# High and low parts of queries and keys: the low part by an accumulating matmul, the placement by DMA

### What does this kernel compute?

```python
def _L0_attn_ref(x, Wq, Wk, Wv, Wo):          # 16 heads of 16, 4 KV heads
    scale = HEAD_DIM ** (-0.5)
    q = (x @ Wq).reshape(B, S, N_KV, GROUP, HEAD_DIM)
    k = (x @ Wk).reshape(B, S, N_KV, HEAD_DIM)
    v = (x @ Wv).reshape(B, S, N_KV, HEAD_DIM)
    scores = jnp.einsum('bqkgd,bskd->bkgqs', q, k) * scale
    scores = jnp.where(causal, jnp.finfo(scores.dtype).min, scores)
    attn = jax.nn.softmax(scores, axis=-1)
    out = jnp.einsum('bkgqs,bskd->bqkgd', attn, v).reshape(B, S, N_EMBD)
    return out @ Wo
...
x = L0_attn_x                                  # (2, 512, 256), float32
xn = _layernorm(x, axis=-1)
x = x + _L0_attn_ref(xn, ...) + _L0_ffn_ref(xn, ...)   # MoE: 16 experts, 4 of them a token, hidden 448
xn = _layernorm(x, axis=-1)
x = x + _L1_attn_ref(xn, ...) + _L1_ffn_ref(xn, ...)   # linear attention; MoE: 8 experts, 2 a token, hidden 128, and a shared one
return x
```

### What was edited?

The low part is made in the bank of the projection: TensorE adds the product of minus the identity (for queries minus the identity divided by the scale) and the high part, with `start=False`, and ScalarE copies what is left. High and low parts stay in `k_parts` and `q_parts`, in the order of the projection, and DMAs within SBUF put them on their partitions: 12 for ka, 3 from ka to kup, 24 for qa. The rows of ones and zeros are filled by ScalarE and GpSimd. VectorE's low parts, the selection matrices, the 48 selection matmuls and 24 copies are gone. The layout of qa, ka and kup goes by steps of 32 partitions instead of 64. The store of the normed rows is issued after the first expert's weights instead of after the third's. The loads of wo0, wq1, wkv1 and wo1 are issued after the placements; the waits for the new transfers stand at the first score, the first probability and the first value product. Queries use banks 5, 6, 1 and 2. The negated row maxima come back by one DMA a group instead of two.

```diff
-        with ExitStack() as placing:
-            hl = placing.enter_context(nc.sbuf_tensor("hl", [P, 2, 2, S], F32R))
-            sel = placing.enter_context(nc.sbuf_tensor("sel", [P, 16, P], F32R))
+        with ExitStack() as splitting:
+            q_parts = splitting.enter_context(nc.sbuf_tensor("q_parts", [P, CC, 2, NTOK], F32R))
...
+        with ExitStack() as splitting:
+            k_parts = splitting.enter_context(nc.sbuf_tensor("k_parts", [P, 2, NTOK], F32R))
...
+        minus = sb("minus", [P, 2, P], F32R)
...
-            for dst, name in ((wq0, "wq0"), (wk0[:], "wk0"), (wv0[:], "wv0"), (wo0, "wo0")):
+            for dst, name in ((wq0, "wq0"), (wk0[:], "wk0"), (wv0[:], "wv0")):
                 sp.dma_start(dst, a[name].rearrange(chunked, p=P)).then_inc(w_in0, 16)
-            for dst, name in ((wq1, "wq1"), (wkv1, "wkv1"), (wo1, "wo1")):
-                sp.dma_start(dst[:], a[name].rearrange(chunked, p=P)).then_inc(w_in1, 16)
 
             def load_expert(m, e, slot):
                 sp.dma_start(m.wug[:, slot], m.wug_dram[e]).then_inc(m.w_loaded, 16)
                 sp.dma_start(m.wd[:, slot], m.wd_dram[e]).then_inc(m.w_loaded, 16)
-
-            def first_experts(m):
-                for e in range(m.ring):
-                    if e:
-                        sp.wait_ge(m.w_loaded, 32 * e)
-                    load_expert(m, e, e)
 
             def store_xn(m, n):
 
@@ -436,10 +438,36 @@
                     sp.wait_ge(m.y_ps, used)
                     load_expert(m, e, e % m.ring)
 
-            first_experts(m0)
+            def place_queries(pair):
+
+                for r, w in ((0, 0), (1, 0), (2, 1)):
+                    at = 32 * (pair % 4)
+                    sp.dma_start(qa[32 * r:32 * r + 32, pair, :].bitcast(F32), q_parts[at:at + 32, pair // 4, w, :].bitcast(F32)
+                                 ).then_inc(q_in[0 if pair < 2 else 1], 16)
+
+            load_expert(m0, 0, 0)
             store_xn(m0, 0)
-            sp.wait_ge(qk_in, 4 * NB)
-            sp.dma_start(kup[64:P].bitcast(F32), ka[0:64].bitcast(F32)).then_inc(kup_ready, 16)
+            for e in range(1, m0.ring):
+                sp.wait_ge(m0.w_loaded, 32 * e)
+                load_expert(m0, e, e)
+            sp.wait_ge(filled, KV)
+            sp.wait_ge(lo_ready, NB)
+            for kv in range(KV):
+                for r, w in ((0, 0), (1, 1), (2, 0)):
+                    sp.dma_start(ka[32 * r:32 * r + HD, kv, :].bitcast(F32), k_parts[HD * kv:HD * (kv + 1), w, :].bitcast(F32)
+                                 ).then_inc(keys_in, 16)
+            sp.wait_ge(lo_ready, 2 * NB)
+            for pair in range(4):
+                place_queries(pair)
+            sp.wait_ge(cleared, 1)
+            sp.wait_ge(keys_in, K_IN)
+            for r in range(3):
+                sp.dma_start(kup[32 * r + HD:32 * r + 2 * HD].bitcast(F32), ka[32 * r:32 * r + HD].bitcast(F32)).then_inc(keys_in, 16)
+            sp.wait_ge(lo_ready, NB + 2 * CC)
+            for pair in range(4, 8):
+                place_queries(pair)
+            for dst, name in ((wo0, "wo0"), (wq1[:], "wq1"), (wkv1[:], "wkv1"), (wo1[:], "wo1")):
+                sp.dma_start(dst, a[name].rearrange(chunked, p=P)).then_inc(w_in1, 16)
             other_experts(m0)
...
-            pool.memset(kup[0:64].bitcast(F32), 0.0).then_inc(kup_ready, 1)
+            pool.iota(one_at[:, 0, :], [[-1, 2], [-2, 2]], base=-96, channel_multiplier=1,
+                      allow_small_or_imprecise_dtypes=True).then_inc(pool_c, 1)
+            pool.memset(kup[:].bitcast(F32), 0.0).then_inc(cleared, 1)
...
-            pool.memset(code, -1000.0).then_inc(pool_c, 1)
             pool.wait_ge(pool_c, 6)
 
-            for n, (rows_of, step) in enumerate(((slice(0, 2), HD), (slice(2, 3), HD), (slice(0, 3, 2), 0), (slice(1, 2), 0))):
-
-                halves = 2 if n < 2 else 1
-                columns = code[:, n, :].rearrange("p (s r d) -> p s r d", s=2, r=4)[:, 0:halves, rows_of, :]
-                pool.iota(columns, [[step, halves], [0, columns.shape[2]], [1, HD]], base=0, channel_multiplier=0,
-                          allow_small_or_imprecise_dtypes=True).then_inc(const, 1)
...
+            pool.memset(vaug[:], 1.0).then_inc(cleared, 1)
+            pool.wait_ge(const, N_CONST)
+            pool.wait_ge(cleared, 2)
+            pool.memset(qa[96:P].bitcast(F32), 0.0).then_inc(cleared, 1)
...
-            def place_block(n):
-
-                for j in range(4):
-                    u = 4 * n + j
-                    act.wait_ge(sel_ps, u + 1)
-                    if n < NB:
-
-                        nc.scalar.activation(ka[:, j, n * S:(n + 1) * S], ps[:, 1 + u % 2, :], ACT.Identity,
-                                             bias=one_at[:, 2, 0:1]).then_inc(qk_in, 1)
-                    else:
-                        half, b = divmod(n - NB, NB)
-                        nc.scalar.copy(qa[:, 4 * half + j, b * S:(b + 1) * S], ps[:, 1 + u % 2, :]).then_inc(qk_in, 1)
-
+            def fill_ka(kv):
+
+                act.wait_ge(cleared, 1)
+                act.wait_ge(ones_ready, 1)
+                nc.scalar.activation(ka[:, kv, :], kup[:, kv, :].bitcast(F32), ACT.Identity, bias=one_at[:, 2, 0:1]).then_inc(filled, 1)
+
+            def fill_kup(kv):
+                nc.scalar.activation(kup[96:P, kv, :], kup[96:P, kv, :].bitcast(F32), ACT.Identity,
+                                     bias=one_at[96:P, 2, 1:2]).then_inc(filled, 1)
+
+            def high_part(n):
+                if n < NB:
+                    act.wait_ge(k_ps, n + 1)
+                    nc.scalar.copy(k_parts[0:KV * HD, 0, n * S:(n + 1) * S], ps[0:KV * HD, 1 + n, :]).then_inc(hi_ready, 1)
+                else:
+                    mm, b = divmod(n - NB, NB)
+                    act.wait_ge(q_ps, n - NB + 1)
+                    nc.scalar.activation(q_parts[:, mm, 0, b * S:(b + 1) * S], ps[:, Q_BANKS[n - NB], :], ACT.Copy,
+                                         scale=SCALE).then_inc(hi_ready, 1)
+
+            def low_part(n):
+                act.wait_ge(low_ps, n + 1)
+                if n < NB:
+                    nc.scalar.copy(k_parts[0:KV * HD, 1, n * S:(n + 1) * S], ps[0:KV * HD, 1 + n, :]).then_inc(lo_ready, 1)
+                else:
+                    mm, b = divmod(n - NB, NB)
+                    nc.scalar.activation(q_parts[:, mm, 1, b * S:(b + 1) * S], ps[:, Q_BANKS[n - NB], :], ACT.Copy,
+                                         scale=SCALE).then_inc(lo_ready, 1)
+
+            for kv in range(3):
+                fill_ka(kv)
             sqrt_var(0)
+            fill_ka(3)
+            act.wait_ge(const, N_CONST)
+            for w, factor in enumerate((1.0, 1.0 / SCALE)):
+                nc.scalar.activation(minus[:, w, :], ident[:], ACT.Copy, scale=-factor).then_inc(filled, 1)
             evacuate_xT(0)
             turn_logits(m0, 0)
+            for kv in range(KV):
+                fill_kup(kv)
+            high_part(0)
+            high_part(1)
+            low_part(0)
+            high_part(2)
+            low_part(1)
+            high_part(3)
+            low_part(2)
+            low_part(3)
             route_exp(m0)
-            act.wait_ge(sel_ready, 1)
-            for n in range(NB + 2 * CC):
-
-                at_least(act, sel_ps, 4 * (n - 1))
-                if n < NB:
-                    act.wait_ge(k_ps, n + 1)
-                    nc.scalar.copy(hl[0:KV * HD, n % 2, 0, :], ps[0:KV * HD, 1 + n, :]).then_inc(hi_ready, 1)
-                else:
-                    act.wait_ge(q_ps, n - NB + 1)
-                    nc.scalar.activation(hl[:, n % 2, 0, :], ps[:, (5 + n - NB) % 8, :], ACT.Copy, scale=SCALE).then_inc(hi_ready, 1)
-                if n:
-                    place_block(n - 1)
-            place_block(NB + 2 * CC - 1)
+            high_part(4)
+            low_part(4)
+            high_part(5)
+            low_part(5)
...
-                    for s in range(2):
-                        row = 64 * s + 3 * HD
-                        act.dma_start(qa[row:row + 2, 2 * kv:2 * kv + 2, b * S:(b + 1) * S].bitcast(F32),
-                                      nmax_dram[g, :, 8 * s:8 * (s + 1), :].rearrange("w (pair t) n -> w pair (t n)", pair=2)
-                                      ).then_inc(nmax_in, 16)
+                    act.dma_start(qa[96:100, 2 * kv:2 * kv + 2, b * S:(b + 1) * S].bitcast(F32),
+                                  nmax_dram[g].rearrange("w (s pair t) n -> (w s) pair (t n)", s=2, pair=2)).then_inc(nmax_in, 16)
...
+                    if n == 0:
+                        for some, count in zip(q_in, Q_IN):
+                            act.wait_ge(some, count)
...
+            dve.wait_ge(pool_c, 1)
+            link(nc.vector.tensor_scalar(one_at[:, 1, :], one_at[:, 0, :], 0.0, None, ALU.is_equal))
+            nc.vector.tensor_reduce(one_at[:, 2, 0:2], one_at[:, 1, :].rearrange("p (s w) -> p s w", s=2), AX.X, ALU.add
```

(122 more changed lines are left out.)

### What does the profiler show before the change?

One profiled execution on the slowest core, in us unless ns is written; L12 is line 12 of the kernel. 1 busy time (PEld: TensorE's weight loads), 2 busy tenths in 40 slices (PEclk: granted clock), 3 DMA queues, 4 the chain that ended last, 5 costly groups with the idle time before them and its releaser, 6 DMA issues.

```text
span 546.2 us, 7964 instructions
## 1 busy us (share of the span) xinstructions
PE 485.7 (89%) x2317; PEld 320.3 (59%) x2317; DVE 291.9 (53%) x915; ACT 184.8 (34%) x432; POOL 147.8 (27%) x170
## 2 busy tenths in 40 slices
PE   2997699999999999999999999999856999789960
PEld 2355367666666666666666666666445445768840
DVE  6957345544445455545545455433299555725535
ACT  1245222223324334334343343344530461114420
POOL 6002132232232223232322222121100002764550
PEclk9979899999999999999999999999868999899995
DMA  9660125144441444144143111100545400341227
GB/s 290 187 184 28 31 89 193 50 148 142 141 132 50 132 140 141 39 143 125 47 140 133 48 33 41 29 22 22 190 138 179 158 0 20 107 95 61 83 82 231
DMA packets 23079, 57.95 MB, mean 106 GB/s; under 512 B 4608, under 2 KB 11136, under 8 KB 22976
## 3 DMA queue, kind: packets, MB, share of 16 engines
q1 hardware_dynamic: 15840, 38.83, 21.9%
q0 software_dynamic: 6720, 18.36, 11.2%
q10 hardware_dynamic: 480, 0.26, 0.2%
HBM read 43.93 MB, written 12.45 MB: 103 GB/s over the span
## 4 chain that ended last, share of the span: by engine, by line
PE 80%; DVE 13%; issue 2%; DMA 2%; ACT 2%; POOL 0%; SPq 0%; DVEq 0%; POOLq 0%; ACTq 0%
PE ps L1250 26%; PE ps L1270 15%; DVE acc L888 4%; PE ps L1261 4%; PE ps L1313 4%; PE ps L1129 4%; PE ps L1284 4%; PE ps L1303 3%; PE ps L1366 3%; PE ps L1237 2%; PE ps L1143 2%; PE ps L1162 2%; PE ps L1177 1%; PE ps L1412 1%; PE ps L1358 1%
## 5 line engine op out<-in xcount | busy, mean ns | idle before, releaser
L1250 PE MATMUL ps<-m0wug,xgT 128*128 x376 | 159.6, 547 | 0.7 <-ACT xgT L573 0.7
L954 DVE CUSTOM_DVE_ANT_0 xT<-ps,mask_qk 128x128 f32<-128x128 f32 (+3 forms) x128 | 62.2, 486 | 84.8 <-PE ps L1284 84.7
L543 POOL DMA_INDIRECT m0y<-vf,m0dest x47 | 49.4, 1051 | 183.4 <-DVE vf L947 183.4
L654 ACT ACTIVATE pT<-ps 128x512 f32<-128x512 f32 (+3 forms) x128 | 56.0, 443 | 121.8 <-PE ps L1303 121.8
L1270 PE MATMUL ps<-m0wd,hT 112*128 x376 | 90.1, 382 | 0.0
L1250 PEld LDWEIGHTS ps<-m0wug,xgT 128*128 128x128 f32 x376 | 65.8, 191 | 39.7 <-issue 39.0
L1270 PEld LDWEIGHTS ps<-m0wd,hT 112*128 112x128 f32 x376 | 68.9, 190 | 13.5 <-issue 5.1
L529 POOL DMA_INDIRECT xg<-m0x,m0ids x47 | 45.7, 972 | 98.7 <-PE ps L1237 57.3
L632 ACT COPY hT<-ps 112x512 f32<-112x512 f32 x47 | 27.5, 586 | 51.1 <-PE ps L1261 50.6
L529 POOL DMA_INDIRECT later<-m1x,m1ids x23 | 21.9, 951 | 80.4 <-DVE m1ids L856 73.7
L947 DVE COPY vf<-ps 128x256 f32<-128x256 f32 x47 | 20.0, 425 | 43.9 <-PE ps L1270 43.9
(11 more groups left out here) (246 smaller groups left out, 663.5 us busy)
## 6 DMA issues: line engine op xcount, KB each, us to landing
m0wug<-in_wug SPq DMA_DIRECT2D x16, 896.0 KB, 4.9
m0wd<-in_wd SPq DMA_DIRECT2D x16, 448.0 KB, 6.5
m0wug<-m0y SPq DMA_DIRECT2D x8, 512.0 KB, 3.7
m0wug<-in_wug SPq DMA_DIRECT2D x1, 2048.0 KB, 9.2
pT<-m1y SPq DMA_DIRECT2D x8, 256.0 KB, 4.5
acc<-in_x SPq DMA_DIRECT2D x2, 512.0 KB, 4.1
m0x<-xn SPq DMA_DIRECT2D x1, 1024.0 KB, 8.5
kup<-ka SPq DMA_DIRECT2D x1, 1024.0 KB, 6.7
```

The lines of the kernel that those rows point to most:

```text
L543: pool.indirect_dma_start(out=m.y_dram, out_offset=bass.IndirectOffsetOnAxis(ap=m.dest[:, n:n + 1], axis=0), in_=ysb[:, n % YBUF, :], in_o ...
L654: nc.scalar.activation(pT[:, kb % 2, j, kb * P:S], ps[:, 1 + n % 2, kb * P:S], ACT.Exp).then_inc(p_sb, 1)
L954: nc.vector.tensor_tensor_reduce(xT[:, 0, 0:L], ps[:, 0, 0:L], mask_qk[:, S - L:S], 1.0, NEG, ALU.add, ALU.max, rowmax[:, g, i:i + 1]).the ...
L1250: last = mm_(ps[:, bank, 0:m.H], xgT[:, t % 2, c, :], m.wug[:, bass.ds(slot, 1), c, part, :].rearrange("p a n -> p (a n)"), start=c == 0, ...
```

### What were the times without the change?

| | |
|---|---|
| median of 3 runs | 548.51 us (548.15 to 548.64) |
| profiled execution, its own time | 548.17 us |
| its span in the trace | 546.2 us |
| mean granted TensorE clock | 0.956 |
| TensorE matmul busy | 485.7 us, 89% of the span |
| VectorE busy | 291.9 us, 53% |
| ScalarE busy | 184.8 us, 34% |
| GpSimd busy | 147.8 us, 27% |
| chain that ended last | PE 80%, DVE 13%, issue 2%, DMA 2%, ACT 2% |

### What did the forecast say?

The chain ahead of the loop bounds its start: removals of 8.9 us, 10.1 with the keys' low parts, less 1.1 us added, start it 9 us earlier, near 49.7 us. Forecast 539.5 us, range 534.5 to 545.5.

### Faster or slower?

Run time stayed within half a per cent, down by 0.43%.

| | before | changed |
|---|---|---|
| median | 548.49 us (20 runs, 546.77 to 550.92) | 546.58 us (20 runs, 544.83 to 549.06) |
| ratio to before | | 0.9957, 95% interval 0.9943 to 0.9972 |
| profiled execution, its own time | 548.17 us | 549.06 us |
| span of the trace | 546.2 us | 547.3 us |
| mean granted TensorE clock in it | 0.956 | 0.940 |

The changed kernel is faster by 0.43%, 1.9 us, though TensorE is busy for 11.5 us less. The forecast was 9 us, with 545.5 us as the upper end of its range.

The account below looks back on a forecast made before the run.

Parts of the forecast that it names:

- all added work: Ahead of the loop: eight fills on ScalarE and 39 transfers within SBUF, together taken off the gain at 1.1 us.
- ScalarE's fills: Ahead of the loop: four fills of ka and four of kup, mostly in ScalarE's idle time; part of the 1.1 us.
- a little: Layer norm at the head: the first three fills may delay its square root slightly; no size of its own.
- The low parts on VectorE: Ahead of the loop, removed: queries' low parts, 2.4 us for four, and keys' two at 0.6 us each.
- its idle time behind TensorE's selections: VectorE between 30 and 45 us: 6.35 us idle, of which 5 us go as token lists queue behind six single matmuls.
- the 16 selection matrices: Ahead of the loop, removed: 3.13 us, mostly beside TensorE's logits, so some 0.8 us gained.
- two more low parts: Ahead of the loop, removed: part of VectorE's low parts, priced at 1.20 us for two of the queries.
- the copy into vaug: Ahead of the loop: the wait for this copy goes, 0.7 us gained.
- kup would land late: Strongest counter-case: transfers at half pace, kup lands near 66 us, first score waits, kernel about 552 us; slower had chance 0.05.
- the gather of the first rows: Ahead of the loop: these gathers share the engines with the new transfers; covered only by the joint 1.1 us.
- The clock in the loop: After the loop's start: the rest follows 9 us earlier unless the granted clock dips elsewhere; no size given.

### Why was the prediction wrong?

The forecast was 539.5 us for a kernel that took 548.49 before and takes 546.58 us changed. Its direction was right; its size was off by a factor of nearly five.

**The main cause: a memset that the sum left out.** The prediction put all added work, ScalarE's fills and the transfers together, at 1.1 us. It named ScalarE's fills only. The memset of qa[96:128] on GpSimd, 6.92 us long, was put at nothing, without a reason. But while it runs, VectorE's tensor_scalar operations stand still. The normed rows, which all work ahead of the loop waits for, were ready at 20.11 us instead of 12.39, 7.7 us late. With the changed kernel's front repaired and its transfers kept, it took 540.70 us, 5.9 us less than the 546.58 us (the interval of that run is 2.2 us either way). The repair was: no memset of qa's rows on GpSimd, the square root ahead of the fills on ScalarE, and the small operation on VectorE that makes the ones moved behind the statistics. Timeline of the changed kernel:

```profile
7.32 3.23 ACT L612 ACTIVATE ka<-kup,one_at 128x1024 fp32r<-128x1024 f32 x3
...
9.16 6.92 POOL L534 MEMSET qa<- 32x8192 f32 x1
9.27 6.84 DVE L773 TENSOR_SCALAR rstd<-mv 128x8 f32<-128x8 f32 x1
10.56 1.28 ACT L575 ACT_TABLE_LOAD   x1
16.15 0.21 ACT L575 ACTIVATE rstd<-rstd 128x8 f32<-128x8 f32 x1 [4.30 <-DVE rstd L773]
...
17.44 2.67 DVE L784 TENSOR_SCALAR xn<-acc,mv,rstd 128x256 f32<-128x256 f32 x8
```

An operation of 0.17 us on eight columns ends where the memset ends (16.11 and 16.08 us). Three runs show the cause. The same memset added to the kernel before made it 6.0 us slower (554.54 us), with the eight operations that write the normed rows at 9.12 us instead of 2.67. Taken out of the changed kernel, it left the operation at 0.17 us, and the kernel at 544.41 us. Cut into eight memsets of the same bytes, it held a tensor_scalar for 0.86 to 0.99 us at a time, and the normed rows were ready 1.7 us earlier; the kernel took 544.62 us, a gain within the noise.

The Trainium skill states this in "SBUF — State Buffer", section "Who interferes with whom": VectorE and GpSimd share a pair of ports, a tensor_scalar within SBUF can take both pairs, and whoever issues first keeps the shared one for its whole instruction. By that rule, the trace agrees: the tensor_scalar was issued 0.11 us after the memset and waited for all of it. The same section lets a tensor_tensor with both inputs in SBUF contend only with GpSimd instructions that read SBUF; the 0.17 us of those beside the memset pieces agree.

**The wait behind it.** Without the memset the front gained 4.3 us, not 6.7, as VectorE then waited 2.66 us for the square root. ScalarE had three fills of ka (3.23 us) ahead of it, and a second table load of 1.28 us between: the fills stand first, so the table for the square root is loaded after them, where in the kernel before it is loaded at 0.81 us, while the engine is idle. The prediction named this delay, as "a little"; in the changed kernel as it stands it is hidden behind the memset. The memset's removal alone brought 2.2 us of the kernel's time. The Trainium skill puts one table load at about 1,283 ns in "ScalarE: Activation LUTs", section "What ACT_TABLE_LOAD costs"; the 1.28 us of the trace agree.

A hold that looks like the same stands at the very head of the changed kernel:

```profile
1.02 3.51 POOL L496 MEMSET kup<- 128x4096 f32 x1
1.10 4.66 DVE L935 TENSOR_SCALAR one_at<-one_at 128x4 f32<-128x4 f32 x1 [1.10 <-POOL one_at L494]
...
5.52 0.21 POOL L502 MEMSET same_head<- 128x128 f32 x1
```

The operation for the ones took 4.66 us, and the statistics, which stand behind it, ended at 9.25 us instead of 8.12 us, 1.1 us late. It ended at 5.76 us, not with the memset of kup at 4.53 us but with the last of the six short memsets that follow it, at 5.73 us. Why these let nothing through, where the pieces of 0.9 us did, is open.

**What was removed: right in its sum, and in part by luck.** The low parts on VectorE, its idle time behind TensorE's selections and the 16 selection matrices were priced at 1.2 + 1.2 + 5 + 0.8 = 8.2 us for the stretch from the last normed row to the token lists (two more low parts of 1.2 us and the copy into vaug at 0.7 us lie behind it). That stretch fell from 37.19 to 28.67 us, by 8.5 us, and VectorE's idle time in it behind the logits fell by 5.2 us where 5 were forecast. But not all of that idle time was the selections' own. In the kernel before, the granted clock was 0.66 between 30 and 40 us, and 0.50 from 32 to 36 us, with TensorE in the chain of waits; in the changed kernel it was 1.00 between 30 and 40 us. Chain of the kernel before:

```profile
22.63 1.92 PE ps L1162 x4
...
29.72 3.73 PE ps L1177 x8
33.46 5.36 PE ps L1162 x8
...
46.85 1.22 PE ps L1177 x4
```

Eight query matmuls took 5.36 us where four take 1.92 at the full clock, and eight of the selections' matmuls 3.73 us where four take 1.22. By these rows nearly 3 us of the old stretch were the price of the low clock; that is an estimate, and no run separates it. The prediction read its idle time from just these microseconds and did not mention the clock. In the changed kernel with its front repaired the clock was 0.50 for a while in this stretch, and the stretch took 30.2 us: 7.0 us won, not 8.5.

**The transfers: a cost where the prediction placed it, but not in the form it took.** It feared that kup would land late and hold the first score. TensorE shows no wait for it: the transfers into kup were issued from 49.49 to 52.66 us, where the forecast had them landed near 47, but the first score came at 62.98 us, not near 53. What was held is the gather of the first rows, which the prediction named in one clause and gave no price of its own: from the end of the token lists to the loop's start it took 9.4 us, where 7.2 us were to be left of 9.12. Without the three transfers into kup it took 6.5 us, which is what VectorE's tables need in that place, so the transfers cost 2.9 us there; the kernel's time fell by only 1.0 us, within the noise. The forecast's allowance for them and for the fills together was 1.1 us.

**The clock in the loop: left open as a proviso, and it cost 1.4 us.** TensorE's work before the loop is shorter now, and the wait for the gathers longer. Busy time and clock, of the kernel before and then of the changed one (columns: length, PE, PEld, DVE, ACT, POOL, granted clock, DMA share, GB/s):

```profile
50.00:58.00 8.00, 4.76 (x16) 2.50 (x16) 6.13 (x17) 4.30 (x8) 3.85 (x4) 1.00 0.22 66
58.00:64.00 6.00, 4.62 (x11) 2.43 (x12) 0.83 (x3) 1.18 (x3) 1.89 (x2) 0.73 0.08 25
```

```profile
50.00:58.00 8.00, 0.00 (x0) 0.00 (x0) 4.11 (x14) 0.00 (x0) 3.04 (x4) 0.50 1.00 158
58.00:64.00 6.00, 5.14 (x10) 2.67 (x11) 0.38 (x3) 1.18 (x3) 1.34 (x2) 0.50 1.01 225
```

With TensorE idle from 48.2 to 58.2 us, its clock fell to 1.2 GHz (0.50), and the loop began at that level: the first four matmuls of the loop took 3.35 us instead of 2.41, and the way to the first down projection 13.32 us instead of 11.92. In the kernel before the clock was at 0.50 too for a while, from 62 to 64 us, but the loop had begun at the full one. This price is not fixed: in single executions it was 13.3 to 13.6 us without the memset, without the transfers into kup and without both, but 12.1 us with the memset in eight pieces and 12.4 us with the front repaired, where the clock rose sooner.

So in the profiled executions: 7.7 us lost at the head, 8.5 won behind it, 0.3 lost in the wait for the first rows and 1.4 at the lower clock. The sum is +0.9 us at 71 us, near the +1.1 us of the spans. The medians, though, differ by 1.9 us the other way. Why the profiled execution of the changed kernel is 2.5 us above its median is not settled, as no other execution left a trace. The medians of all six further kernels moved to the side that this sum gives them; their intervals are 1 to 3 us either way.

### What carries over to other kernels?

Work put on an idle GpSimd is not free while VectorE is on the critical path: look for VectorE operations of a few columns that take microseconds, and see what instruction of GpSimd ends with them. When idle time is read from a stretch, read the granted clock of that stretch too. Put a long memset where VectorE waits anyway, or make it needless by contracting over the rows that are used, which brought the loop's start forward by 4.3 us here, against 1.3 us by cutting it into pieces. Ahead of the first function of ScalarE that needs a table, put nothing that can wait; and when small transfers replace compute, ask which other transfer, here the gather, falls due in the same microseconds.

### What did the runs show of the hardware?

- A memset on GpSimd took the same time for 64 partitions (3.50 us in the kernel before) as for 128 (3.51 us in the changed kernel) at 4,096 columns, and 6.92 us for 32 partitions at 8,192: 0.84 to 0.86 ns a column, at 32, 64 and 128 partitions alike. Clearing 32 rows of qa was dearer than clearing all of kup.
- The eight operations that aggregate the statistics took 0.64 us beside GpSimd's memset of vaug, as they did in the kernel before without one, and tensor_tensor operations 0.17 us beside the memset pieces. A tensor_scalar on eight columns took 6.84 us beside the long memset instead of 0.17.
- The one queue issued the 12 transfers of 64 KB in 8.63 us and the 12 of 128 KB in 7.59 us: 0.6 to 0.7 us each, ahead of their landing. The second twelve of 128 KB took 11.14 us, beside the gathers and kup's transfers.
- Three transfers of 256 KB from 16 partitions each took 5.4 to 9.6 us to land, beside the gathers and the queries; one of 1,024 KB from 64 partitions had taken 6.7 us.
